# Expert dispatch and combine by indirect DMA in a two-layer transformer kernel, with the rank mask on VectorE

**Profiler page.** One profiled execution on the slowest core, in us unless ns is written; L12 is line 12 of the kernel. 1 busy time (PEld: TensorE's weight loads), 2 busy tenths in 40 slices (PEclk: granted clock), 3 DMA queues, 4 the chain that ended last, 5 costly groups with the idle time before them and its releaser, 6 DMA issues. The chain is left out here.

```text
span 2344.8 us, 27059 instructions
## 1 busy us (share of the span) xinstructions
PE 1662.7 (71%) x8032; PEld 795.8 (34%) x8032; DVE 1778.5 (76%) x4025; ACT 1330.0 (57%) x2853; POOL 419.1 (18%) x402
## 2 busy tenths in 40 slices
PE   2573763787688767887678767887688867856858
PEld 1121121122452226322462226322462226323527
DVE  1534789698968979698968989698968988489662
ACT  1240883478635785368635785368735785368322
POOL 0001122111300232012310132012310131024000
PEclk8795885799789878999799888899799878966979
DMA  5414121220462023420453023520354003311303
GB/s 102 84 45 76 20 52 23 44 23 1 111 137 43 1 61 104 98 28 1 97 121 73 0 61 105 99 28 1 92 118 77 0 1 104 75 12 37 115 0 95
DMA packets 145925, 138.76 MB, mean 59 GB/s; under 512 B 13208, under 2 KB 129256, under 8 KB 145768
## 3 DMA queue, kind: packets, MB, share of 16 engines
q1 hardware_dynamic: 145774, 136.99, 27.1%
HBM read 115.39 MB, written 21.04 MB: 58 GB/s over the span
## 5 line engine op out<-in xcount | busy, mean ns | idle before, releaser
L692 POOL TENSOR_TENSOR ranks<-back_arena 128x512 f32<-128x512 f32 x256 | 303.8, 1193 | 854.5 <-ACT back_arena L1165 743.5
L1315 DVE TENSOR_REDUCE mx<-PS 128x1 f32<-128x512 f32 x512 | 336.0, 684 | 145.9 <-PE PS L772 142.2
L1136 ACT ACTIVATE back_arena<-PS,ntrial 128x512 bf16<-128x512 f32 x512 | 362.0, 712 | 26.1 <-issue 21.7
L1079 ACT ACTIVATE front_arena<-PS 128x512 f32<-128x512 f32 x512 | 293.0, 613 | 141.5 <-PE PS L784 140.4
L867 PE MATMUL PS<-back_arena 96*128 96x512 bf16 x512 | 217.6, 457 | 128.8 <-ACT back_arena L1136 125.9
L772 PE MATMUL PS<-front_arena 120*128 120x512 f16 x512 | 215.9, 431 | 102.5 <-DMA front_arena<-parts 83.3
L1176 ACT ACTIVATE back_arena<-PS 128x512 f32<-128x512 f32 x256 | 148.7, 596 | 234.4 <-PE PS L931 233.1
L1024 PE MATMUL PS<-xeT,w 128*128 128x128 f32 x1536 | 241.4, 314 | 51.6 <-ACT ye L1214 32.5
L1556 DVE SCALAR_TENSOR_TENSOR back_arena<-PS,back_arena 128x512 f32<-128x512 f32 x256 | 167.4, 687 | 123.5 <-ACT back_arena L1176 121.7
L784 PE MATMUL PS<-front_arena 121*128 121x512 f16 x512 | 198.3, 405 | 67.8 <-DVE mx L1315 30.7
L1024 PEld LDWEIGHTS PS<-xeT,w 128*128 128x128 f32 x1536 | 219.5, 221 | 77.8 <-issue 52.5
(11 more groups left out here) (236 smaller groups left out, 2569.2 us busy)
## 6 DMA issues: line engine op xcount, KB each, us to landing
w<-in_L_ffn_w_kernel SPq DMA_DIRECT2D x128, 344.0 KB, 3.7
front_arena<-parts SPq DMA_DIRECT2D x48, 512.0 KB
wo<-in_L_ffn_wo_kernel SPq DMA_DIRECT2D x64, 320.0 KB, 4.0
parts<-front_arena SPq DMA_DIRECT2D x24, 768.0 KB, 4.6
back_arena<-parts SPq DMA_DIRECT2D x96, 128.0 KB, 6.3
front_arena<-parts SPq DMA_DIRECT2D x48, 128.0 KB
xin<-in_L_attn_x SPq DMA_DIRECT2D x8, 256.0 KB, 15.7
out<-xres SPq DMA_DIRECT2D x8, 256.0 KB, 6.6
```

Of the source, the lines that this page charges most:

```text
L692: pool.tensor_tensor(work[:, j % 4, :], ranked[:, j % 4, :], far[:, j % 4, :], ALU.subtract).then_inc(rank_masked.sem, rank_masked.one())
L1079: act.activation(probs0[:, w % RING, :], bank(to[0]), ACT.Exp, scale=SCALE0).then_inc(prob0.sem, prob0.one())
L1136: act.activation(junk[:, n % 2, :], bank(4 + at % 2), ACT.Sign, scale=(1.0, FAR)[r], bias=ntrial[:, r, i:i + 1], accum_out=signs[:, r, i:i ...
L1315: dve.tensor_reduce(mx0[:, g:g + 1], bank(to[0]), AX.X, ALU.max).then_inc(tile_maxed.sem, tile_maxed.one())
```

**Old kernel.**

- time, median of 3 runs: 2340.09 us (2336.43 to 2347.21)
- profiled execution: 2346.52 us, its span 2344.8 us
- PE (TensorE) busy: 1662.7 us, 71%
- PEld (weight load, overlaps PE) busy: 795.8 us, 34%
- DVE (VectorE) busy: 1778.5 us, 76%
- ACT (ScalarE) busy: 1330.0 us, 57%
- POOL (GpSimd) busy: 419.1 us, 18%
- mean granted TensorE clock: 0.842 of full speed
- DMA: 138.76 MB, mean 59 GB/s

**Reference program.**

```python
x = x + _L0_attn_ref(_layernorm(x), ...)    # 16 heads, softmax attention
x = x + _L0_ffn_ref(_layernorm(x), ...)     # 8 low-rank experts, gates per sequence
x = x + _L1_attn_ref(_layernorm(x), ...)    # 8 heads, top-k sparse attention
x = x + _L1_ffn_ref(_layernorm(x), ...)     # 8 experts, top-2 routing with capacity

# _L1_attn_ref, the selection
k = max(int(S * SPARSITY), 1)               # 51 of 512
thr = jax.lax.top_k(scores, k)[0][..., k - 1:k]
masked = jnp.where(scores >= thr, scores, -jnp.inf)
probs = jax.nn.softmax(masked, axis=-1)

# _L1_ffn_ref: 8 groups of 512 tokens, 8 experts, capacity C = 128
dispatch, combine = _gating_top2(logits, C)                     # G S E C
expert_inputs = jnp.einsum('GSEC,GSM->EGCM', dispatch, x)
layer_w0 = jnp.einsum('EGCM,EMH->EGCH', expert_inputs, w0_kernel)
layer_w1 = jnp.einsum('EGCM,EMH->EGCH', expert_inputs, w1_kernel)
hidden = jax.nn.gelu(layer_w0, approximate=True) * layer_w1
expert_outputs = jnp.einsum('EGCH,EHM->EGCM', hidden, wo_kernel)
out = jnp.einsum('EGCM,GSEC->GSM', expert_outputs, combine)
```

**Change tried.** Dispatch and combine no longer go by one-hot matrices. VectorE writes each token's two slot numbers as integers (a token dropped for capacity gets the number 1024). GpSimd issues eight indirect DMAs that scatter the normalised rows of 128 tokens each to `xe_dram`; SyncE loads the slots back into `xe_rows`, and TensorE transposes them into `xeT`. Each expert's output is stored to `ye_dram`; after the last of them GpSimd issues eight indirect DMAs that gather rows per token, and VectorE adds them, scaled by the gates, to the residual in eight instructions. The mask of the ranking moves from GpSimd to VectorE as one scalar_tensor_tensor per tile, (score <= trial) * score, with two work tiles in place of four, and ScalarE's `far` copy goes. All `ORDER` strings are replaced; of these only GpSimd's is shown. Semaphore declarations, buffer layouts and renamed waits are left out below as well.

```diff
@@ -60,29 +59,30 @@
...
-        "p0 m3 m2*19 f1 m2*3 f1 m2*5 f1 m2*2 p0 m2*4 f1"),
+        "e4*4 p0 m3*9 m2 f1*3 p0 f1 e3*4"),
...
@@ -191,6 +191,8 @@
         parts1_dram = nc.dram_tensor("parts1", (2, 3, 128, S), BF16, kind="Internal").ap()
+        xe_dram = nc.dram_tensor("xe", (SLOTS, D), F32, kind="Internal").ap()
+        ye_dram = nc.dram_tensor("ye_all", (SLOTS + 1, D), F32, kind="Internal").ap()
         ones0_dram = nc.dram_tensor("ones0", (H0, S), F16, kind="Internal").ap()
@@ -310,6 +310,9 @@
         ye = sb("ye", [CAP, E1, D])
+        xe_rows = sb("xe_rows", [CAP, E1, D])
+        y_rows = sb("y_rows", [128, 2, NT, D])
+        slots = sb("slots", [128, 2, NT], U32)
 
@@ -592,6 +595,15 @@
 
+                yield
+                if b == 0:
+                    sp.wait_ge(slots_clear.sem, 32)
+                sp.wait_ge(xe_scattered.sem, xe_scattered.at(b + 1, 0))
+                if b:
+                    sp.wait_ge(xeT_psum.sem, xeT_psum.at(b, 0))
+                sp.dma_start(xe_rows[:], xe_dram.rearrange("(e s) d -> s e d", e=E1)
+                             ).then_inc(xe_loaded.sem, xe_loaded.dma())
+
             def experts(b):
@@ -599,6 +611,12 @@
                         load_expert(n + STREAM)
+                    yield
+                    sp.wait_ge(ye_ready.sem, ye_ready.at(b, e + 1))
+                    if b and e == 0:
+                        sp.wait_ge(y_gathered.sem, y_gathered.at(b, 0))
+                    sp.dma_start(ye_dram[e * CAP:(e + 1) * CAP, :], ye[:, e, :]
+                                 ).then_inc(ye_stored.sem, ye_stored.dma())
                 yield
@@ -681,20 +697,35 @@
                                        ).then_inc(xsum_ready[1].sem, xsum_ready[1].one())
-                for what, r, i in steps_rank:
-                    if what == "rank":
-                        for j in (i, i + 1):
-                            yield
-                            pool.wait_ge(rank_copied.sem, rank_copied.at(b, j + 1))
-                            pool.wait_ge(far_ready.sem, far_ready.at(b, j + 1))
-                            if j >= 4:
-                                pool.wait_ge(rank_done.sem, rank_done.at(b, j - 3))
-                            pool.tensor_tensor(work[:, j % 4, :], ranked[:, j % 4, :], far[:, j % 4, :], ALU.subtract
-                                               ).then_inc(rank_masked.sem, rank_masked.one())
                 yield
                 inverse_root(1, b, 0)
-
-            in_order(ORDER["POOL"], proj, after, mid)
+                for c in range(2):
+                    for t in range(NT):
+                        yield
+                        if b == 0:
+                            pool.wait_ge(slots_clear.sem, 32)
+                        else:
+                            pool.wait_ge(xe_loaded.sem, xe_loaded.at(b, 0))
+                        pool.wait_ge(xn_ready[1].sem, xn_ready[1].at(b, 1))
+                        pool.wait_ge(slots_ready.sem, slots_ready.at(b, c + 1))
+                        pool.indirect_dma_start(
+                            xe_dram, bass.IndirectOffsetOnAxis(ap=slots[:, c, t:t + 1], axis=0), xn[1][:, t, :], None,
+                            bounds_check=SLOTS - 1, oob_is_err=False
+                        ).then_inc(xe_scattered.sem, xe_scattered.dma())
+
+            def experts(b):
+                for c in range(2):
+                    for t in range(NT):
+                        yield
+                        pool.wait_ge(ye_stored.sem, ye_stored.at(b + 1, 0))
+                        if b:
+                            pool.wait_ge(out_ready.sem, out_ready.at(b, 0))
+                        pool.indirect_dma_start(
+                            y_rows[:, c, t, :], None, ye_dram, bass.IndirectOffsetOnAxis(ap=slots[:, c, t:t + 1], axis=0),
+                            bounds_check=SLOTS, oob_is_err=False
+                        ).then_inc(y_gathered.sem, y_gathered.dma())
+
+            in_order(ORDER["POOL"], proj, after, mid, experts)
 
@@ -759,7 +790,7 @@
                 if b >= 3:
-                    pe.wait_ge(out_ready.sem, out_ready.at(b - 3, 1))
+                    pe.wait_ge(ye_ready.sem, ye_ready.at(b - 2, 0))
                 pe.wait_ge(stack0.sem, stack0.at(b + 1, 0))
@@ -978,20 +1008,12 @@
                 mm.then_inc(count_psum.sem, count_psum.one())
-                for n in range(2 * NT):
-                    side, t = divmod(n, NT)
+                for side in range(2):
                     yield
-                    pe.wait_ge(comb_ready.sem, comb_ready.at(b, n + 1))
-                    if n >= 1:
-                        pe.wait_ge(combT_ready.sem, combT_ready.at(b, n))
+                    pe.wait_ge(xe_loaded.sem, xe_loaded.at(b + 1, 0))
                     for e in range(4):
-                        mm = pe.transpose(turned(7)[:, e, :], comb[:, n % 2, e * CAP:(e + 1) * CAP], ident[:])
-                    mm.then_inc(combT_psum.sem, combT_psum.one())
-                    pe.wait_ge(disp_ready.sem, disp_ready.at(b, n + 1))
-                    if n == NT:
-                        pe.wait_ge(xeT_ready.sem, xeT_ready.at(b, 1))
-                    pe.matmul(bank(6), xn[1][:, t, :], disp, start=(t == 0), stop=(t == NT - 1)
-                              ).then_inc(disp_used.sem, disp_used.one())
+                        mm = pe.transpose(turned(6 + side)[:, e, :], xe_rows[:, 4 * side + e, :], ident[:])
+                    mm.then_inc(xeT_psum.sem, xeT_psum.one())
 
@@ -1031,14 +1053,6 @@
                 down(E1 - 1)
-                yield
-                pe.wait_ge(combT_ready.sem, combT_ready.at(b, 2 * NT))
-                pe.wait_ge(ye_ready.sem, ye_ready.at(b, E1))
-                for t in range(NT):
-                    for e in range(E1):
-                        mm = pe.matmul(turned(1)[:, t, :], combT[:, e, t * 128:(t + 1) * 128], ye[:, e, :],
-                                       start=(e == 0), stop=(e == E1 - 1))
-                mm.then_inc(out_psum.sem, out_psum.one())
 
@@ -1162,8 +1176,6 @@
                                            ).then_inc(rank_copied.sem, rank_copied.one())
-                            act.activation(far[:, j % 4, :], bank(4 + seen % 2), ACT.Relu, scale=FAR,
-                                           bias=ntrial[:, 1, j:j + 1]).then_inc(far_ready.sem, far_ready.one())
                             count(seen, 1, j)
@@ -1194,23 +1206,19 @@
                 act.activation(rt[:, 1, :, :], rt[:, 0, :, :], ACT.Exp).then_inc(logit_exp.sem, logit_exp.one())
-                for n in range(2 * NT):
-                    side, t = divmod(n, NT)
+                for side in range(2):
                     yield
-                    act.wait_ge(combT_psum.sem, combT_psum.at(b, n + 1))
-                    if b and n == 0:
-                        act.wait_ge(out_psum.sem, out_psum.at(b, 0))
-                    act.activation(combT[:, 4 * side:4 * side + 4, t * 128:(t + 1) * 128], turned(7),
-                                   ACT.Identity).then_inc(combT_ready.sem, combT_ready.one())
-                    if t == NT - 1:
-                        yield
-                        act.wait_ge(disp_used.sem, disp_used.at(b, n + 1))
-                        act.activation(xeT[:, side * 512:(side + 1) * 512], bank(6), ACT.Identity
-                                       ).then_inc(xeT_ready.sem, xeT_ready.one())
+                    act.wait_ge(xeT_psum.sem, xeT_psum.at(b, side + 1))
+                    if b and side == 0:
+                        act.wait_ge(gate_up.sem, gate_up.at(b, 0))
+                    act.activation(xeT[:, side * 512:(side + 1) * 512], bank(6 + side), ACT.Identity
+                                   ).then_inc(xeT_ready.sem, xeT_ready.one())
 
...
                     act.wait_ge(ye_psum.sem, ye_psum.at(b, e + 1))
+                    if b and e == 0:
+                        act.wait_ge(ye_stored.sem, ye_stored.at(b, 0))
                     act.activation(ye[:, e, :], PS[:, 0, HALF:HALF + D], ACT.Identity
@@ -1446,16 +1455,23 @@
                     for j in pair:
                         yield
+                        if j >= 2:
+                            dve.wait_ge(rank_done.sem, rank_done.at(b, j - 1))
+                        dve.scalar_tensor_tensor(work[:, j % 2, :], ranked[:, j % 4, :], trial[:, 1, j:j + 1],
+                                                 ranked[:, j % 4, :], ALU.is_le, ALU.mult
+                                                 ).then_inc(rank_masked.sem, rank_masked.one())
+                    for j in pair:
+                        yield
                         dve.wait_ge(rank_masked.sem, rank_masked.at(b, j + 1))
-                        used(j, dve.max(below[:, j, 0:8], work[:, j % 4, :]))
+                        used(j, dve.max(below[:, j, 0:8], work[:, j % 2, :]))
                     for j in pair:
                         yield
                         dve.wait_ge(dve_step.sem, last[j])
```

(87 more changed lines are left out.)

**Outcome.** Change in run time: -6.3%.

The changed kernel took 2191.62 us (median of 4 runs, 2187.11 to 2194.52) against 2338.26 us for the kernel before beside it, a ratio of 0.937 (95% interval 0.933 to 0.941): 147 us less. The prediction had 2312 us and a range that ended at 2265 us, so the direction was right and the size far too small.

What follows compares the result with a forecast made beforehand. VectorE, at 76% of the span, was taken as nearest to a limit. Waits won less added work gave 40 us over eight batches, the drain returned 10: 2340 - 40 + 10 = 2310 us; predicted 2312, range 2265 to 2385.

Steps and rivals of the forecast that it cites:

- 5 were forecast: Steady-state batch: 10 us of VectorE waits won less 5 us of added VectorE work, minus 5 us a batch.
- VectorE's balance: VectorE, per batch: loses about 22 us of passes and additions, gains 24 us of masks and 3 of gathered additions.
- The mask: Ranking on VectorE: 32 masks of 128x512 a batch at 0.752 us, the nearest row's time, so 24 us.
- the gathered additions: Combine on VectorE: eight quarter-size additions a batch, estimated at 3 us.
- The waits to be won back: VectorE's idle 3 and 12 us in two windows should shrink with ScalarE's and TensorE's work; 10 us a batch won.
- two windows: Ranking, ScalarE full, and experts with sparse attention, TensorE leading: VectorE idle 3 and 12 us of 20 us each.
- The drain: End of the kernel: store, eight serial gathers and an addition replace one PSUM group, about 10 us given back, a guess.
- The way to the other side: Waits stay, coming from order, and VectorE's added 5 us shows, or scatters stall GpSimd: about 2385 us; slower 0.30.

**Why the prediction was wrong in size.**

The main cause of the 147 us is the work that the change takes off GpSimd, ScalarE and TensorE. With that work left out of the kernel before, in its old order of steps, it took 2187 us against 2337; with three pieces of it put back into the changed kernel as dead weight, results that nobody reads, that took 2368 us against 2192. In the changed kernel the pieces cost 84 us (ScalarE's clamped copies), 58 us (GpSimd's passes) and 45 us (TensorE's combine) when put back one at a time; dispatch's share was not put back. The step from work to time goes over VectorE, busy 81% of the changed kernel: ScalarE's and TensorE's shares reach it as waits, and GpSimd's as longer instructions of its own.

A batch in the steady state (the time from one product of the score Gram matrix to the next, without the first) fell from 264.2 to 238.3 us, by 25.9 us where 5 were forecast. The old order with the work left out has 244.6 us, so 19.6 of the 25.9 us come with the work alone.

Point by point:

- VectorE's balance, the work it loses against the work it gains, was forecast at plus 5 us a batch and was minus 2 (1778.5 to 1764.9 us over eight batches). The mask was right (0.752 us forecast, 0.756 measured), the gathered additions nearly (3 us a batch forecast, 18.1 / 8 = 2.3 measured). What failed was leaving every other VectorE instruction at its old length, a term put at nothing. GpSimd's mask passes had lengthened them: with those passes cut to 8 columns, in the old order and beside the other cuts, VectorE's busy time fell by 64 us at an unchanged count, and with 32 passes a batch put back into the changed kernel it rose by 56 us and the time by 58. The rows that the prediction used gave a sign of it. The additions of 128x512 that build the matrices stood at 796 ns, and the same operation on the same shape elsewhere in that window at 691; without GpSimd's passes the first took 692. The other addition in that window (busy us, mean ns | idle before):

```profile
L1489 DVE TENSOR_TENSOR back_arena<-back_arena 128x512 f32<-128x512 f32 x1 | 0.7, 691 | 0.0
```

- The Trainium skill says so in SBUF — State Buffer, section "Who interferes with whom": a VectorE pass in a two-port mode, or one with two SBUF inputs against a GpSimd pass that reads SBUF, and the GpSimd pass keep each other out, while a reduction on this chip is never held. The traces agree on VectorE's side. The standardising tensor_scalar passes took 587 ns in the kernel before and 346 after; the masks with two SBUF inputs took 903 ns with GpSimd's passes put back and 756 without; the row maximum, a reduction, took 1208 ns before and 1205 after. In which mode the standardising passes ran, and whether GpSimd's passes were held in turn, no run here shows.
- The waits to be won back were forecast at 10 us a batch; VectorE's idle time fell by 22 (43.6 to 21.3 us a batch). This was the larger error. The forecast counted idle time in two windows only, one where ScalarE is full and one where TensorE leads. For the work alone its 10 us came out, in part by luck: the old order with the work left out wins 10.5 us of idle time a batch. The other 12 came only with the new arrangement, which at the same time gives VectorE 5.5 us more to do a batch (211.5 to 217.0): the added work went into waits, where the forecast charged it in full. In the new order a piece also costs more than the waits for it, because engines work off one list each: 22 us a batch of copies on ScalarE held up the activations behind them for experts and projections, which is where 38 of the 84 us came back when the copies were put back (the row maximum itself waited only 14 us more).
- The drain, from the last batch's Gram product to the end, was forecast at 10 us worse, as a guess, and was 7 us worse (349.5 to 356.8 us). The series of scatter, load, store and gather does show there: TensorE waited 21.0 us for the last scattered rows and VectorE 17.0 us for the last gather. But the old order with the work left out has a drain of 327.0 us. Against that the changed kernel lost 30 us, of which less work hid all but 7, so the guess was near by luck.
- The way to the other side, that waits come from the order of the work and not from its amount, is refuted for the whole: the old order used the freed room by itself, 150 us. It holds for one part: leaving out seven eighths of the combine in the kernel before gained 10 us and nothing in the steady state (264.1 against 264.2 us a batch), since the combine ran while the next batch's queries were being loaded. And GpSimd's scatters and gathers, 1.02 and 1.01 us each on GpSimd, stalled nothing before the drain: the two waits just named are the only ones of TensorE for scattered rows and of VectorE for a gather, and VectorE's waits for GpSimd's reciprocal roots were 5.8 us over the run before and after.
- The order still matters once the work is gone. Issuing the load of the next batch's queries behind the ranking's edge rows in SyncE's list of the changed kernel, as before, cost 113 us. And the changed kernel's VectorE carries 51 us more than the kernel before with the work left out (1764.9 against 1714.3 us) in the same time. How much of that the new order earns, how much the new path over DRAM, and how much another arrangement of the old order would, was not separated. With the three pieces put back the changed kernel still takes 261.8 us a batch against 264.2 before and loses its 31 us in the drain (377.4 against 349.5 us); one other order of the old work came out at 2392 us, slower.

**What to carry to other kernels.**

An engine for which the busiest one hardly waits can still set its time: compare the mean length of the same instruction in stretches with and without GpSimd's passes before pricing a move, and count the lengthening of every bystander. Price work taken off an in-order engine by everything that stands behind it in its list, not by the waits for that work alone. And a long wait in front of one instruction proves little: follow the chain to what the next batch needs, here a load that hid the whole combine.

**What was new on the hardware.**

An indirect DMA of 128 rows of 512 bytes occupies GpSimd for 1.02 us (scatter) and 1.01 us (gather) with about 0.3 us between two, and what waited for the last scatter of the run went on 2.2 us after GpSimd began it, for the last gather 3.3 us. With GpSimd's 128x512 passes put back into the changed kernel, most of VectorE's masks kept their length (median 744 ns, 743 without the passes), but the longest took 7.5 us, where the longest without them took 1.2. The rise of the mean from 756 to 903 ns lies in some 30 of the 256 masks, most of them longer by 0.6 to 1.4 us.
